# Moving the fifth transposed chunk of a fused attention behind the projections, and a fourth bank for their ring

## The chip, the cores and the metric

The kernel runs on one core of one Trainium2 chip. The metric is the device time of one execution in microseconds. A core has TensorE (matmuls, written to the eight banks of PSUM; its weight loads are shown as an engine of their own, PEld), VectorE (DVE), ScalarE (ACT), GpSimd (POOL) and SyncE (SP, which here only issues DMAs). Each engine works through its own instructions in the order of the program and is held by semaphores.

## The reference, cut to what matters

`x` has 64 blocks of 128 tokens of width 128, `ctx` 64 blocks of 77 keys. Four layers are added to `x` one after the other: an attention to `ctx` with 16 heads of width 8, a dense mixture of eight experts, a second attention to `ctx` with 16 heads of width 64, and a routed mixture that takes two of eight experts. The change is in the second attention:

```
qh, kh, vh = heads(q @ Wq), heads(k @ Wk), heads(v @ Wv)      # q = layernorm(x), k = v = ctx
dots = einsum('bhid,bhjd->bhij', qh, kh) * 64 ** -0.5
attn = softmax(where(mask, -max, dots), -1)
out  = einsum('bhij,bhjd->bhid', attn, vh) -> (b, n, h * d)
x    = x + out @ Wo + bo
```

## The kernel before, in words

`build` (L2292) calls the four layers in turn. The second attention is `fused_attention` (L743 to L1236). It multiplies the weights beforehand: `A[h] = Wk[h] Wq[h]^T` and `VW[h] = Wv[h] Wo[h]` (`weights`, eight pieces, L927, L946, L1029, L1127). So for each head the projection of the context with `A` gives "K" (128 rows, matched directly with the normalised `x`), and that with `VW` gives "V" already of the output's width 128.

The work is cut into 128 **units**: unit `n` is one block of 128 tokens and one half of the heads (8 of 16). A group is four blocks, that is eight units: first half for its four blocks, then second half (`unit`, L760). For one unit the steps are:

- `scores` (TensorE, L1168): mask and `x` times K in two banks `S`, 2 x 308 columns for eight heads of 77 keys.
- `softmax` (VectorE, L1055): maximum over keys (L1059), subtraction into `Pm` (L1063). `exponential` (ScalarE, L978). `totals` (VectorE, L1067): sum and reciprocal. `weigh` (POOL, L925): the probabilities times the reciprocal.
- `transposes` (TensorE, L1186): the 616 columns of probabilities are turned in five chunks, four of 128 columns and one of 104 (`CH`, `LASTROWS`). The four go to the first bank of `PT`, the fifth to the second.
- `turned` (ScalarE, L983): copies the four chunks (L987, 128x512) and then the fifth (L990, 104x128) from PSUM to `PTs`.
- `values` (TensorE, L1199): five matmuls with the chunks of `PTs` as weights and the rows of `VF` (V, flattened over heads and keys by a DMA through HBM, `flatten`, L890) into `Y`. Each float32 matmul is two passes with a weight load each, so ten. For the first unit of a group a matmul with the bias comes first (L1207).
- `add`, `renew` (VectorE): add `Y` to `X` after the second half, and new statistics of the row.

Beside these there are **front jobs**, which prepare what later units need: for every unit two K jobs and two V jobs, and for every group one for the normalised `x` (`xt`) and one for the context (`ct`). `schedule` (L768 to L782) lists them by slot: in slot `n` the order is K, V, K, V, and where `n % 8 == 2` `xt` and `ct` follow. `place` numbers all jobs; job `k` has bank `k % R3` of the ring `R`. TensorE may write that bank when `ring_done` says that the job `R3` before has been read out. ScalarE reads each job out: K (L969, the rounded high part), V (L975), `xt`, `ct`. For K, `xt` and `ct` VectorE then makes the low part from the same bank (L1052), and that releases it; for V ScalarE's copy does. The matmuls of the jobs and scores are three passes (`passes`, L56: high by high, high by low, low by high), the rows of L58 to L60.

A **slot** `n` is one turn of the loops. The order within it, by hand:

- TensorE (L1223): `scores(n + 1)`, `transposes(n - 1)`, the front jobs, `values(n - 1)`.
- ScalarE (L997): `turned(n - 1)`, the first front job, `exponential(n + 1)`, the other front jobs.
- VectorE (L1101): `add(n - 2)`, at `n % 8 == 0` the statistics of the next group, `softmax(n + 1)`, the first two front jobs, `totals(n + 1)`, the other front jobs, at `n % 8 == 1` the scaling of the next group, `renew(n - 2)`.
- POOL: `weigh(n + 1)`. SP: the DMAs of `flatten(n + 5)`.

The last four units have no front jobs beside them. PSUM's eight banks are `S` 2, `PT` 2, `R` 3, `Y` 1.

Of the kernel before, what the change touches and what calls it, by code (L numbers as in the profile page):

```python
# [11 lines left out]
F32 = mybir.dt.float32  # L12
# [9 lines left out]
P = 128  # L22
# [111 lines left out]
def attention(nc, const, X, MV, layer, x_in, ctx_in, mask_in, wq, wk, wv, wo, bo, signs):  # L134
# [50 lines left out]
    with ExitStack() as ctx:  # L185
# [9 lines left out]
        S = ctx.enter_context(nc.psum_tensor(tag + "S", [P, 2, 512], F32))  # L195
        PT = ctx.enter_context(nc.psum_tensor(tag + "PT", [P, 2, 512], F32))
        R = ctx.enter_context(nc.psum_tensor(tag + "R", [P, RB, 512], F32))
# [152 lines left out]
        with nc.Block() as block:  # L350
# [63 lines left out]
            def _(act):  # L414
                class do:
# [36 lines left out]
                    def transposes(u, st):  # L452
                        for cc in range(2):
                            act.wait_ge(pt_full, 2 * u + cc + 1)
                            nc.scalar.copy(PTs[:, st % 2, cc, :], PT[0:KL, cc, :]).then_inc(pt_done, 1)  # L455

# [147 lines left out]
            def _(pe):  # L604
# [12 lines left out]
                class do:  # L617
# [59 lines left out]
                    def transposes(u, st):  # L677
                        pe.wait_ge(exp_done, u + 1)
                        for cc in range(2):
                            for k in range(4):  # L680
                                last = pe.transpose(PT[0:KL, cc, k * P:(k + 1) * P], Sm[:, st % 2, 4 * cc + k, :],  # L681
                                                    const.ident[:])
# [60 lines left out]
def fused_attention(nc, const, X, MV, ctx_in, mask_in, wq_t, wk_t, wv_t, wo, bo, VS):  # L743
# [8 lines left out]
    HW = HH * KL  # L752
    NU = 2 * NB
    CH = 5
    LASTROWS = HW - (CH - 1) * P
    VB, FB, PB = 3, 7, 3
    R3 = 3
    tag = "L1_"

    def unit(n):  # L760

        g, s, j = n // 8, n // 4 % 2, n % 4
        return g, s, j, GB * g + j
# [21 lines left out]
    with ExitStack() as ctx:  # L785
        def sb(name, shape, dt=F32):
            return ctx.enter_context(nc.sbuf_tensor(tag + name, shape, dt))

        def sem(name):
            owned.append(nc.alloc_semaphore(tag + name))  # L790
            return owned[-1]

        S = ctx.enter_context(nc.psum_tensor(tag + "S", [P, 2, 512], F32))
        PT = ctx.enter_context(nc.psum_tensor(tag + "PT", [P, 2, 512], F32))
        R = ctx.enter_context(nc.psum_tensor(tag + "R", [P, R3, 512], F32))
        Y = ctx.enter_context(nc.psum_tensor(tag + "Y", [P, 512], F32))

# [17 lines left out]
        Pm = sb("Pm", [P, PB, HW])  # L815
        PTs = sb("PTs", [P, 2, CH, P])
# [17 lines left out]
        hi_done = sem("hi_done")  # L834
        ring_done = [sem(f"ring_done{i}") for i in range(R3)]
        vs_out = [sem(f"vs_out{i}") for i in range(VB)]
# [9 lines left out]
        pt_done = sem("pt_done")  # L846
# [12 lines left out]
        def wait_released(eng, *keys):  # L859

            last = {}
            for key in keys:
                k = place[key]
                last[k % R3] = max(last.get(k % R3, 0), k // R3 + 1)
            for bank, count in last.items():
# [5 lines left out]
        with nc.Block() as block:  # L871
# [72 lines left out]
            @block.scalar  # L944
            def _(act):
                def weights(i):  # L946
                    act.wait_ge(made, i + 1)
                    dst = (A if i < 4 else VW)[0][:, i % 4 * 4:i % 4 * 4 + 4, :]
                    nc.scalar.copy(dst.rearrange("p h d -> p (h d)"), R[:, i % R3, :]).then_inc(w_hi, 1)

                def front(key):
                    k = place[key]
                    bank = k % R3
                    act.wait_ge(ring_full, k + 1)
                    if key[0] == "xt":
                        g = key[1]
                        if g >= 2:
                            act.wait_ge(s_full, 8 * (g - 1))
                        nc.scalar.copy(xT[0][:, g % 2, :], R[:, bank, :]).then_inc(hi_done, 1)
                    elif key[0] == "ct":  # L960
                        g = key[1]
                        if g >= 2:
                            act.wait_ge(ring_full, place["v", 8 * (g - 2) + 7, 1] + 1)
                        nc.scalar.copy(cT[0][:, g % 2, :], R[:, bank, 0:GB * KL]).then_inc(hi_done, 1)
                    elif key[0] == "k":
                        half, h = key[1:]
                        if half >= 2:
                            act.wait_ge(s_full, 4 * (half - 1))
                        nc.scalar.copy(K[0][:, half % 2, :, h * KL:(h + 1) * KL],  # L969
                                       R[:, bank, 0:GB * KL].rearrange("p (b k) -> p b k", k=KL)).then_inc(hi_done, 1)  # L970
                    else:
                        n, q = key[1:]
                        if n >= VB:
                            act.wait_ge(vs_out[n % VB], 16 * (n // VB))
                        nc.scalar.copy(VR[:, n % VB, 512 * q:512 * (q + 1)], R[0:KL, bank, :]  # L975
                                       ).then_inc(ring_done[bank], 1)

                def exponential(n):  # L978
                    act.wait_ge(sub_done, n + 1)
                    p = Pm[:, n % PB, :]  # L980
                    nc.scalar.activation(p, p, ACT.Exp).then_inc(exp_done, 1)

                def turned(n):  # L983
                    if n >= 2:
                        act.wait_ge(val_done, n - 1)
                    act.wait_ge(pt_full, 2 * n + 1)
                    nc.scalar.copy(PTs[:, n % 2, 0:CH - 1, :].rearrange("p c q -> p (c q)"), PT[:, 0, :]  # L987
                                   ).then_inc(pt_done, 1)
                    act.wait_ge(pt_full, 2 * n + 2)
                    nc.scalar.copy(PTs[0:LASTROWS, n % 2, CH - 1, :], PT[0:LASTROWS, 1, 0:P]).then_inc(pt_done, 1)  # L990

                for i in range(8):
                    weights(i)
                for key in fronts[-1]:
                    front(key)
                exponential(0)
                for n in range(NU):  # L997
                    todo = list(fronts.get(n, ()))
                    if n:
                        turned(n - 1)  # L1000
                    if todo:
                        front(todo.pop(0))
                    if n + 1 < NU:
                        exponential(n + 1)
                    for key in todo:
                        front(key)
                turned(NU - 1)

            @block.vector
            def _(dve):  # L1010
# [18 lines left out]
                def weights(i):  # L1029
                    W = A if i < 4 else VW  # L1030
                    hi, lo = [w[:, i % 4 * 4:i % 4 * 4 + 4, :].rearrange("p h d -> p (h d)") for w in W]
                    dve.wait_ge(w_hi, i + 1)
                    nc.vector.tensor_tensor(lo, R[:, i % R3, :], hi.bitcast(F32), ALU.subtract).then_inc(w_lo, 1)

# [91 lines left out]
            def _(pe):  # L1126
# [59 lines left out]
                def transposes(n):  # L1186
                    pe.wait_ge(p_done, n + 1)
                    if n:
                        pe.wait_ge(pt_done, 2 * n - 1)
                    for c in range(CH - 1):  # L1190
                        last = pe.transpose(PT[:, 0, c * P:(c + 1) * P], Pm[:, n % PB, c * P:(c + 1) * P],  # L1191
                                            const.ident[:])
                    last.then_inc(pt_full, 1)
                    if n:
                        pe.wait_ge(pt_done, 2 * n)
                    pe.transpose(PT[0:LASTROWS, 1, 0:P], Pm[:, n % PB, (CH - 1) * P:HW], const.ident[:]
                                 ).then_inc(pt_full, 1)

                def values(n):  # L1199
                    g, s, j, b = unit(n)  # L1200
                    pe.wait_ge(vf_loaded[n % FB], 32 * (n // FB + 1))
                    before = GB * g + s * j
                    if before:
                        pe.wait_ge(x_done, before)
                    pe.wait_ge(pt_done, 2 * n + 2)
                    if s == 0 and j == 0:
                        pe.matmul(Y[:], const.ident[:], bo_all[:].unsqueeze(1).to_broadcast([P, GB, P]),  # L1207
                                  start=True, stop=False, skip_group_check=True)
                    for c in range(CH):
                        rows = P if c < CH - 1 else LASTROWS  # L1210
                        last = pe.matmul(Y[:, j * P:(j + 1) * P], PTs[0:rows, n % 2, c, :], VF[0:rows, n % FB, c, :],  # L1211
                                         start=False, stop=s == 1 and c == CH - 1, skip_group_check=True)
                    last.then_inc(val_done, 1)
# [9 lines left out]
                for n in range(NU):  # L1223
                    if n + 1 < NU:
                        scores(n + 1)
                    if n:
                        transposes(n - 1)
                    for key in fronts.get(n, ()):
                        front(key)
                    if n:  # L1230
                        values(n - 1)
                transposes(NU - 1)
                values(NU - 1)

        nc.clear_and_free_semaphores(owned)
# [1128 lines left out]
```

## Time and profile before

| what | us |
|---|---|
| median of 3 runs | 2607.44 |
| lowest, highest run | 2594.34, 2610.66 |
| the profiled execution | 2599.7 |
| its span | 2597.6 |

The second attention lies between about 1146 and 1916 us of the span, its slots from about 1192 us. In the rows further on, times are in us from the start of the span unless a column says ns. A row of the timeline is one instruction, or several of a kind merged (`x10`): start, duration, engine, line of the kernel, operation, output and inputs, and in brackets the idle time of the engine before it and what ended it. Ends of TensorE's matmuls are modelled, so neighbours overlap; their starts are to be compared. `L_` stands before the names of this attention's tiles. "PE" are the matmuls and "PEld" their weight loads.

### The profile page before, as it was taken

The numbers are of one execution on the slowest core, as the hardware profiler recorded it, in microseconds if no ns is written. First come the engines' busy times: TensorE is split into PE (matmuls) and PEld (weight loads), VectorE is DVE, ScalarE is ACT, GpSimd is POOL, SyncE is SP. The second block draws the span as 40 slices with busy tenths as digits, with TensorE's granted clock in tenths as the row PEclk, the third lists the DMA queues.
The fourth block names the chain that finished last, engine by engine and source line by source line (L and its number), as shares of the span: only waits on it lengthen the run. The fifth ranks groups of instructions, "written<-read, shape, count | busy, mean of one in ns | idle before, by whom it ended". The sixth has DMA issues, their size and how long they took to land. (4 is left out here: it accounts for less than half of the span.)

```text
span 2597.6 us, 38872 instructions
## 1 busy us (share of the span) xinstructions
PE 2113.3 (81%) x12582; PEld 1759.2 (68%) x12582; DVE 1691.6 (65%) x3663; ACT 1199.3 (46%) x2260; POOL 722.2 (28%) x820
## 2 busy tenths in 40 slices
PE   5988998898578899978999999999980008999992
PEld 5888888887366677757888888888860006777771
DVE  6666666665577877755777777777773005777775
ACT  3555555553333444435555555555540004655551
POOL 3211221220314300001222222222244772444341
PEclk9998999998789999988999999999995558999996
DMA  1000000000098300013444444444401115666665
GB/s 29 14 14 6 13 13 6 13 3 1 25 142 205 113 0 0 0 37 106 118 117 117 117 115 122 112 122 113 119 27 33 52 52 195 210 206 215 198 218 194
DMA packets 291947, 228.11 MB, mean 88 GB/s; under 512 B 29589, under 2 KB 268697, under 8 KB 286624
## 3 DMA queue, kind: packets, MB, share of 16 engines
q1 hardware_dynamic: 282720, 209.44, 29.4%
q0 software_dynamic: 9088, 16.94, 1.9%
q8 instruction: 72, 1.18, 0.2%
q14 instruction: 67, 0.55, 0.1%
HBM read 141.87 MB, written 86.27 MB: 88 GB/s over the span
## 5 line engine op out<-in xcount | busy, mean ns | idle before, releaser
L928 POOL TENSOR_TENSOR L_Pm<-L_Pm,L_inv 128x616 f32<-128x616 f32 x128 | 155.8, 1217 | 548.5 <-DVE L_inv L1072 548.5
L2244 ACT ACTIVATE E_G<-E_U,E_B 128x512 f32<-128x512 f32 x256 | 176.6, 691 | 224.7 <-PE E_U L60 223.9
L701 PE MATMUL L_R<-L_V,L_PTs 77*128 77x72 f32 x2048 | 249.8, 276 | 0.0
L701 PEld LDWEIGHTS L_R<-L_V,L_PTs 77*128 77x128 f32 x2048 | 247.5, 195 | 2.8
L1928 POOL DMA_INDIRECT slots_out<-E_YS,E_XI x156 | 167.0, 1070 | 249.6 <-DVE E_YS L1961 206.6
L58 PE MATMUL E_Y<-E_GP,E_W 128*128 128x512 f32 x412 | 175.4, 426 | 47.5 <-DVE E_GP L2220 36.8
L987 ACT COPY L_PTs<-L_PT 128x512 f32<-128x512 f32 x128 | 75.2, 587 | 293.0 <-PE L_PT L1191 293.0
L397 POOL CAST L_kbd<-L_kst 32x308 fp32r<-32x308 f32 x256 | 112.4, 439 | 343.9 <-DVE L_kst L529 332.3
L2220 DVE TENSOR_TENSOR E_GP<-E_G,E_GP 128x512 fp32r<-128x512 f32 x256 | 189.7, 741 | 8.8
L1946 DVE SCALAR_TENSOR_TENSOR E_G<-E_U,E_BI,E_SL 128x512 f32<-128x512 f32 x156 | 117.1, 750 | 115.0 <-ACT E_SL L1996 93.3
L455 ACT COPY L_PTs<-L_PT 77x512 f32<-77x512 f32 x256 | 138.2, 583 | 95.1 <-PE L_PT L681 92.7
L1059 DVE TENSOR_REDUCE L_top<-L_S 128x8 f32<-128x616 f32 x128 | 102.2, 799 | 118.5 <-PE L_S L60 118.5
L449 ACT ACTIVATE L_Sm<-L_Sm 128x616 f32<-128x616 f32 x128 | 91.8, 717 | 189.5 <-DVE L_Sm L550 189.5
L1211 PEld LDWEIGHTS L_Y<-L_VF,L_PTs 128*128 128x128 f32 (+1 forms) x1280 | 161.0, 191 | 26.0 <-issue 14.3
L1996 ACT ACTIVATE E_SL<-E_U,E_BI 128x512 f32<-128x512 f32 x156 | 107.5, 689 | 142.2 <-PE E_U L60 77.5
L2029 PE MATMUL E_T<-ident,E_XI 128*128 128x128 f32 x156 | 24.2, 279 | 180.9 <-DMA E_BI<-L_ffn_bias 180.9
L1211 PE MATMUL L_Y<-L_VF,L_PTs 128*128 128x128 f32 (+1 forms) x1280 | 164.5, 275 | 5.3 <-ACT L_PTs L990 5.3
L59 PE MATMUL E_Y<-E_GP,E_W 128*128 128x512 f32 x412 | 163.2, 396 | 0.0
L60 PE MATMUL E_Y<-E_GP,E_W 128*128 128x512 f32 x412 | 162.7, 395 | 0.0
L2218 DVE CAST E_GP<-E_G 128x512 fp32r<-128x512 f32 x256 | 120.8, 472 | 51.6 <-ACT E_G L2244 49.5
L58 PEld LDWEIGHTS E_Y<-E_GP,E_W 128*128 128x128 f32 x412 | 77.8, 189 | 110.9 <-DVE E_GP L2220 51.1
L681 PE MATMUL L_PT<-ident,L_Sm 128*77 128x128 f32 x1024 | 150.6, 295 | 2.5 <-ACT L_Sm L449 1.6
(266 smaller groups left out, 5890.3 us busy)
## 6 DMA issues: line engine op xcount, KB each, us to landing
E_W<-weight_parts SPq DMA_DIRECT2D x39, 1024.0 KB, 6.0
values_flat<-L_VR SPq DMA_DIRECT2D x128, 308.0 KB
L_VF<-values_flat SPq DMA_DIRECT2D x128, 256.0 KB
E_W<-weight_parts SPq DMA_DIRECT2D x39, 512.0 KB, 6.7
slots_in<-E_blank SPq DMA_DIRECT2D x1, 10140.0 KB, 86.5
E_XI<-slots_in SPq DMA_DIRECT2D x39, 260.0 KB, 2.8
E_YI<-slots_out SPq DMA_DIRECT2D x16, 512.0 KB, 6.3
L_VF<-values_flat SPq DMA_DIRECT2D x128, 52.0 KB
```

The costliest lines, as they stand in the source:

```text
L58: nc.tensor.matmul(out, left[0], right[0], start=start, stop=False)
L59: nc.tensor.matmul(out, left[0], right[1], start=False, stop=False)
L60: return nc.tensor.matmul(out, left[1], right[0], start=False, stop=stop)
L455: nc.scalar.copy(PTs[:, st % 2, cc, :], PT[0:KL, cc, :]).then_inc(pt_done, 1)
L681: last = pe.transpose(PT[0:KL, cc, k * P:(k + 1) * P], Sm[:, st % 2, 4 * cc + k, :], const.ident[:])
L701: last = pe.matmul(R[:, bank, k * VW:(k + wide) * VW], PTs[:, st % 2, slot // 4, slot % 4 * P:(slot % 4 + 1) * P], V[:, par, j, head:head ...
L928: nc.gpsimd.tensor_tensor(p, p, inv[:, n % PB].unsqueeze(2).to_broadcast([P, HH, KL]), ALU.mult).then_inc(p_done, 1)
L1211: last = pe.matmul(Y[:, j * P:(j + 1) * P], PTs[0:rows, n % 2, c, :], VF[0:rows, n % FB, c, :], start=False, stop=s == 1 and c == CH - 1, ...
L1928: nc.gpsimd.indirect_dma_start(prep.YD, bass.IndirectOffsetOnAxis(ap=XI[:, i % XB, j, P:P + 1].bitcast(U32), axis=0), YS[i % 2][:, j, :], ...
L2218: nc.vector.tensor_copy(GP[0][:, c % 4, :], G[:, c % 4, :]).then_inc(h_done, 1)
L2220: nc.vector.tensor_tensor(GP[1][:, c % 4, :], G[:, c % 4, :], GP[0][:, c % 4, :].bitcast(F32), ALU.subtract).then_inc(l_done, 1)
L2244: nc.scalar.activation(G[:, c % 4, :], U[:, c % 4, :], ACT.Gelu, bias=B1[:, c:c + 1]).then_inc(g_done, 1)
```

## The change

The ring of projections gets a fourth bank, and `PT` is cut to one. The fifth transposition goes to the first columns of that one bank. It is therefore taken out of `transposes` into `last_transpose`, which TensorE runs after the front jobs and before `values`, and which waits until ScalarE has copied the four chunks. On ScalarE the copy of the fifth chunk becomes `turned_rest`, at the end of the slot, after all front jobs. In `values` the wait for that copy is moved from before the first chunk to before the fifth; `transposes` waits for both copies of the unit before instead of the first.

```diff
-    R3 = 3
+    R3 = 4
...
-        PT = ctx.enter_context(nc.psum_tensor(tag + "PT", [P, 2, 512], F32))
+        PT = ctx.enter_context(nc.psum_tensor(tag + "PT", [P, 512], F32))
...
                     act.wait_ge(pt_full, 2 * n + 1)
-                    nc.scalar.copy(PTs[:, n % 2, 0:CH - 1, :].rearrange("p c q -> p (c q)"), PT[:, 0, :]
+                    nc.scalar.copy(PTs[:, n % 2, 0:CH - 1, :].rearrange("p c q -> p (c q)"), PT[:]
                                    ).then_inc(pt_done, 1)
+
+                def turned_rest(n):
                     act.wait_ge(pt_full, 2 * n + 2)
-                    nc.scalar.copy(PTs[0:LASTROWS, n % 2, CH - 1, :], PT[0:LASTROWS, 1, 0:P]).then_inc(pt_done, 1)
+                    nc.scalar.copy(PTs[0:LASTROWS, n % 2, CH - 1, :], PT[0:LASTROWS, 0:P]).then_inc(pt_done, 1)
...
                     for key in todo:
                         front(key)
+                    if n:
+                        turned_rest(n - 1)
                 turned(NU - 1)
+                turned_rest(NU - 1)
...
                 def transposes(n):
                     pe.wait_ge(p_done, n + 1)
                     if n:
-                        pe.wait_ge(pt_done, 2 * n - 1)
+                        pe.wait_ge(pt_done, 2 * n)
                     for c in range(CH - 1):
-                        last = pe.transpose(PT[:, 0, c * P:(c + 1) * P], Pm[:, n % PB, c * P:(c + 1) * P],
-                                            const.ident[:])
+                        last = pe.transpose(PT[:, c * P:(c + 1) * P], Pm[:, n % PB, c * P:(c + 1) * P], const.ident[:])
                     last.then_inc(pt_full, 1)
-                    if n:
-                        pe.wait_ge(pt_done, 2 * n)
-                    pe.transpose(PT[0:LASTROWS, 1, 0:P], Pm[:, n % PB, (CH - 1) * P:HW], const.ident[:]
+
+                def last_transpose(n):
+                    pe.wait_ge(pt_done, 2 * n + 1)
+                    pe.transpose(PT[0:LASTROWS, 0:P], Pm[:, n % PB, (CH - 1) * P:HW], const.ident[:]
                                  ).then_inc(pt_full, 1)
...
-                    pe.wait_ge(pt_done, 2 * n + 2)
...
                     for c in range(CH):
                         rows = P if c < CH - 1 else LASTROWS
+                        if c == CH - 1:
+                            pe.wait_ge(pt_done, 2 * n + 2)
...
                     for key in fronts.get(n, ()):
                         front(key)
                     if n:
+                        last_transpose(n - 1)
                         values(n - 1)
                 transposes(NU - 1)
+                last_transpose(NU - 1)
                 values(NU - 1)
```

## Rows read from the trace of the kernel before

**Rows 1.** Windows: stretch, its length, busy time (count) by engine, clock, DMA.

```profile
core 0: us, PE busy (x) PEld busy (x) DVE busy (x) ACT busy (x) POOL busy (x), PEclk, DMA share, GB/s
550.00:600.00 50.00, 44.28 (x341) 41.40 (x341) 34.82 (x90) 25.26 (x47) 8.03 (x17) 0.93 0.00 0
...
1400.00:1450.00 50.00, 48.77 (x324) 40.91 (x324) 36.61 (x81) 27.94 (x65) 12.95 (x11) 1.00 0.43 118
...
1893.00:1914.00 21.00, 15.72 (x123) 13.99 (x122) 12.30 (x25) 7.39 (x16) 5.72 (x5) 1.00 0.11 31
```

**Rows 2.** Waits of the weight loads, 1200 to 1880 us: total, times, longest.

```profile
PEld L_R L58 <- DVE L_K L1052: 46.2, 121, 2.4
```

**Rows 3.** Timeline of TensorE's matmuls in one ordinary slot.

```profile
1404.75 0.30 PE L60 MATMUL L_R<-L_cT,L_A 128*128 128x308 f32 x1
1405.12 0.46 PE L58 MATMUL L_R<-L_VW,L_cT 128*77 128x512 f32 x1
1405.42 0.40 PE L59 MATMUL L_R<-L_VW,L_cT 128*77 128x512 f32 x1
...
1405.88 1.27 PE L1211 MATMUL L_Y<-L_VF,L_PTs 128*128 128x128 f32 x10
1407.00 0.30 PE L1181 MATMUL L_S<-L_mb,ident_bf 128*128 128x308 bf16 x1
```

**Rows 4.** Timeline of ScalarE in the same slot.

```profile
1403.48 0.59 ACT L987 COPY L_PTs<-L_PT 128x512 f32<-128x512 f32 x1 [2.16 <-PE L_PT L1191]
1403.97 0.27 ACT L990 COPY L_PTs<-L_PT 104x128 f32<-104x128 f32 x1
...
1404.66 0.72 ACT L981 ACTIVATE L_Pm<-L_Pm 128x616 f32<-128x616 f32 x1
1405.29 0.57 ACT L975 COPY L_VR<-L_R 77x512 f32<-77x512 f32 x1
1405.75 0.42 ACT L969 CAST L_K<-L_R 128x308 fp32r<-128x308 f32 x1
1406.08 0.58 ACT L975 COPY L_VR<-L_R 77x512 f32<-77x512 f32 x1
```

**Rows 5.** Timeline of VectorE in the same slot.

```profile
1402.99 0.80 DVE L1059 TENSOR_REDUCE L_top<-L_S 128x8 f32<-128x616 f32 x1 [1.54 <-PE L_S L60]
1403.83 0.80 DVE L1063 TENSOR_TENSOR L_Pm<-L_S,L_top 128x616 f32<-128x616 f32 x1
```

**Rows 6.** Timeline in a slot with `n % 8 == 2`: ScalarE's first V, TensorE's `xt`.

```profile
1393.29 0.57 ACT L975 COPY L_VR<-L_R 77x512 f32<-77x512 f32 x1
...
1393.91 0.66 PE L1147 MATMUL L_R<-ident,L_xn 128*128 128x128 f32 x4
```

**Rows 7.** Timeline in a slot with `n % 8 == 0`: second V, next scores.

```profile
1382.59 0.59 ACT L975 COPY L_VR<-L_R 77x512 f32<-77x512 f32 x1
...
1383.47 0.30 PE L1181 MATMUL L_S<-L_mb,ident_bf 128*128 128x308 bf16 x1
```

**Rows 8.** Timeline, slots with `n % 8` of 1 (bias) and 2.

```profile
1387.69 1.02 PE L1207 MATMUL L_Y<-L_bo_all,ident 128*128 128x512 f32 x2
...
1391.00 0.80 DVE L1059 TENSOR_REDUCE L_top<-L_S 128x8 f32<-128x616 f32 x1 [0.18 <-PE L_S L60]
...
1394.08 0.58 ACT L975 COPY L_VR<-L_R 77x512 f32<-77x512 f32 x1
...
1396.33 0.30 PE L1181 MATMUL L_S<-L_mb,ident_bf 128*128 128x308 bf16 x1
```

**Rows 9.** Timeline of the first slot without front jobs, near the end.

```profile
1895.41 0.27 ACT L990 COPY L_PTs<-L_PT 104x128 f32<-104x128 f32 x1
1895.80 1.19 PEld L1211 LDWEIGHTS L_Y<-L_VF,L_PTs 128*128 128x128 f32 x10 [1.10 <-issue]
...
1896.10 0.72 ACT L981 ACTIVATE L_Pm<-L_Pm 128x616 f32<-128x616 f32 x1 [0.42 <-DVE L_Pm L1063]
...
1897.02 0.30 PE L1181 MATMUL L_S<-L_mb,ident_bf 128*128 128x308 bf16 x1
```

## The prediction

> **What bounds the kernel now.** I read the page first, then the windows of the second attention, then the waits of TensorE's weight loads, then one loop turn ("slot") instruction by instruction on three engines. In the windows the reader sees TensorE nearly full in this stage, busy 48.8 of 50 us at granted clock 1.00, which is 2.4 GHz, with VectorE and ScalarE far from full [rows 1]. So TensorE's gaps are what can be won. The waits show one that repeats: the first weight load of a value projection waits 121 times, 46.2 us in all, for VectorE's low part of a K projection [rows 2]. That is the ring of three banks: the fourth projection of a slot (second V) needs the bank of the first (first K).
>
> In the slot [rows 3]: the last K pass starts at 1404.75. Passes of 308 columns follow each other by 0.14 us, so the second V would start at 1404.89 and its second pass, 0.23 us on, at 1405.12. That pass starts at 1405.42. The ring costs 0.30 us in each of some 122 slots, 36.6 us.
>
> TensorE's order is not the only loop here. In the same slot VectorE's maximum waits 1.54 us for the scores' end; the subtraction behind it ends at 1404.63 [rows 5] and ScalarE's exponential starts at 1404.66 [rows 4]. Behind it ScalarE runs first V (1405.29), second K (1405.75), second V (1406.08), closely packed: each starts before the one ahead of it has ended, by 0.09 to 0.11 us. So the time of ScalarE's evictions in a slot is fixed by the end of the slot's scores, not by when TensorE makes the projections.
>
> **The change part by part.**
>
> *Ring of four.* A front job now waits for the job four back: the same job of the slot before, done long ago. Gain 0.30 us per slot if nothing else is late.
>
> *Fifth transposition behind the projections.* The same instructions are issued, 0.11 us of TensorE moved, none added. Its new wait, for the first four chunks' copy, is over at 1403.48 + 0.59 = 1404.07 [rows 4], and the transposition comes more than 1 us after that: nothing, the projections hide it. The next unit's transpositions now wait for both copies of the unit before; these belong to an earlier slot, with a whole scores group between: nothing. SP's and POOL's queues get no new instruction and are passed by none. VectorE's wait before its subtraction needs transpositions two units old: nothing.
>
> *Fifth copy behind the evictions.* Here is the price. ScalarE's 104x128 copy stood at 1403.97, long before it was needed. It is now last in ScalarE's order, behind the second V, and TensorE's fifth values matmul waits for it; behind that matmul stand the next scores, and for those waits VectorE's maximum. So the chain scores, maximum, subtraction, exponential, three evictions, copy, fifth matmul, scores becomes a loop of its own.
>
> Its time in an ordinary slot. Second V starts at 1406.08 and lasts 0.58; with the overlap of 0.10 the copy starts at 1406.56 and, at 0.27 [rows 4], ends at 1406.83. A weight load that waited for ScalarE started 0.05 us after the eviction's end (1393.29 + 0.57, then 1393.91) [rows 6]: 1406.88. From a waiting weight load to the first scores pass ten passes took 1.22 us (1895.80 to 1897.02) [rows 9]; running freely ten take 1.12 [rows 3], 0.112 each, so the load itself is 0.10. The fifth chunk is two passes: the scores start at 1406.88 + 0.10 + 0.22 = 1407.20. Before, they start at 1407.00 [rows 3]. The slot is **0.20 us longer, not 0.30 shorter**: TensorE would be ready 0.5 us earlier and waits.
>
> By position n mod 8 of the slot, from these same steps:
> - 3, 4, 5, 6, 7: +0.20 each, 1.00.
> - 0: VectorE makes statistics first, so the evictions come later. Second V at 1382.59: copy 1383.07, end 1383.34, load 1383.39, scores 1383.71 against 1383.47 [rows 7]: +0.24.
> - 1: the values begin with a bias matmul of 1.02 us [rows 8]. It comes before the fifth chunk on TensorE and covers the copy, so here the ring's gain stands: -0.30.
> - 2: two more jobs (normalised input, context), which in ScalarE's order also stand ahead of the copy. Second V at 1394.08 [rows 8]; input at 1394.56; context 0.49 later (as the equally large copy 1403.48 to 1403.97), 1395.05; the fifth copy 0.32 later (context is as large as a K eviction, 0.42 less 0.10), 1395.37; end 1395.64, load 1395.69, scores 1396.01 against 1396.33: -0.32. But VectorE waited only 0.18 us before this slot's maximum [rows 8], and the scores now come 0.30 earlier: it is 0.1 late. -0.22.
>
> Eight slots: 1.00 + 0.24 - 0.30 - 0.22 = +0.72; fifteen such groups +10.8 us. The last slots: two odd ones -0.1 together; then four units without projections, in which the copy now stands behind the exponential: 1896.10 + 0.63 = 1896.73, end 1897.00, scores at 1897.37 against 1897.02 [rows 9], +0.35 each, 1.4 us. The weights' prologue is bound by TensorE's own passes and not by banks: nothing. **Sum +12 us.** The profiled execution took 2599.7 us (span 2597.6), so 2612. That execution lies 8 us under the median of the three runs, 2607.4, and inside their spread.
>
> *Bounds.* Not shown in the trace of before: a fifth matmul that waits with four done ahead of it. Below: load latency nothing, the load's own time 0.07 (as from 1405.12 to 1405.42 less 0.23 [rows 3]) and ScalarE 0.02 quicker into the second V: 0.10 less per late slot, sum near +2, 2602. Above: the same semaphore's other case, 1895.41 + 0.27 to 1895.80, shows 0.12 instead of 0.05 [rows 9], and the copy without overlap behind the eviction is 0.10 later: 0.17 more, with 95 or so late slots and those at 2 some 18 us, 2630. I take 0.05, since the wait stands alone at its load, as in rows 6, while in rows 9 the load has two other waits with it.
>
> The Trainium skill ("Perfetto Trace Analysis", Identifying Performance Opportunities, on consistent bubbles) says that a gap that recurs on the engine that should be saturated can mean too few buffers for the next tile. The trace agrees as to the cause: 46.2 us behind one bank [rows 2]. By that rule alone the fourth bank would give all 36.6 us back; the sum above says that ScalarE's order takes them.
>
> **The rivals.**
>
> *The gain stands (faster).* If the fifth copy is not late, each of 122 slots loses 0.30 us: 2599.7 - 36.6 = 2563. For it: TensorE is the fullest engine and the ring its largest wait. Against it: the copy would have to be at TensorE by 1406.77 - 0.30 = 1406.47 (fifth chunk's place now, eight passes after 1405.88, less the gain), and second V alone occupies ScalarE until 1406.66. It decides at 0.4 us. Chance 0.09.
>
> *The clock falls (slower).* TensorE's idle time becomes one gap of about 0.5 us per slot where it was 0.3. In the first attention, with TensorE idle 5.7 of 50 us, the granted clock is 0.93 [rows 1], a mean of 1.2 and 2.4 GHz. If the second attention came to 0.93, its 710 us would lose 7%, 50 us: 2662. It decides at the point where these gaps are enough for the lower level. Against it: the last units idle 5.3 of 21 us, 0.9 us at a time, at clock 1.00 [rows 1]. Chance 0.06. The Trainium skill ("TensorE: Matmul & The Clock Gate", A second HAM failure mode: psum-queue depth-cycling) tells of short idles between groups of matmuls, from cycling through PSUM banks, that made the clock swing; the rows named here speak against it for this stage.
>
> *The wait costs its upper bound (slower).* Everything as forecast, but with 0.12 us of latency and no overlap: 2630, at the limit of what tells. Chance 0.08, half of it beyond the limit.
>
> **How the numbers follow.** Forecast 0.77, the three rivals 0.09, 0.06 and 0.08. About 1% (26 us) is what a measurement tells from no change. Faster by over 1% is the first rival, 0.09. Slower by over 1% is the second and half the third, 0.10, and 0.01 for a mix: 0.11. The rest, 0.80, is within 1%. The likeliest case's own range is 2602 to 2630; with the runs' own spread (2594 to 2611 before, that is 8 us to either side) I give 2594 to 2632.
>
> **What would show it.** Right: the wait of a V projection's weight load for VectorE is gone; a new wait of the values' weight load for ScalarE's 104x128 copy, about 95 to 110 times and 0.4 to 0.5 us each; ScalarE's copy directly behind the second V; ordinary slots near 5.55 us instead of 5.35, slots at 1 near 5.9 instead of 6.2; clock 1.00. Wrong: slots at 5.05 us with TensorE unbroken (first rival), a granted clock under 1.00 in this stage (second), or the ring's wait still there.

## The result and the profile after

In 20 runs each, the changed kernel takes 2609.65 us and the kernel before 2603.39 us (medians); the ratio is 1.0023, 95% interval 1.0014 to 1.0033. So the change costs 6 us, 0.2%: the forecast's direction, and about half of the 12 us forecast. The two profiled executions differ by more (spans 2597.6 and 2610.5 us), but 7.5 us of that lie ahead of the second attention, in code that is the same in both: its first matmul starts at 1159.07 and at 1166.60.

The waits of TensorE's weight loads, 1200 to 1890 us of the changed kernel (total, times, longest), answer to [rows 2]:

```profile
PEld L_Y L1217 <- ACT L_PTs L992: 49.1, 105, 0.7
PEld L_Y L1217 <- issue: 7.2, 30, 0.2
PEld L_S L1186 <- DVE L_Pm L1068: 3.6, 2, 2.0
```

The wait of 46.2 us at the ring is gone, and one of 49.1 us has come: the values' fifth matmul for ScalarE's copy (now L992). An ordinary slot shows it on TensorE, to set beside [rows 3]. First the weight loads:

```profile
1421.81 0.14 PEld L58 LDWEIGHTS L_R<-L_VW,L_cT 128*77 128x77 f32 x1
...
1422.64 0.97 PEld L1217 LDWEIGHTS L_Y<-L_VF,L_PTs 128*128 128x128 f32 x8
1424.05 0.30 PEld L1217 LDWEIGHTS L_Y<-L_VF,L_PTs 104*128 104x128 f32 x2 [0.43 <-ACT L_PTs L992]
```

And the matmuls of that slot:

```profile
1421.81 0.30 PE L60 MATMUL L_R<-L_cT,L_A 128*128 128x308 f32 x1
1421.95 0.39 PE L58 MATMUL L_R<-L_VW,L_cT 128*77 128x512 f32 x1
...
1424.37 0.30 PE L1186 MATMUL L_S<-L_mb,ident_bf 128*128 128x308 bf16 x1
```

The second V follows the second K after 0.14 us, without a gap. Eight of the ten values passes run, then the ninth's load waits 0.43 us. ScalarE in the same slot, beside [rows 4]:

```profile
1420.67 0.59 ACT L987 COPY L_PTs<-L_PT 128x512 f32<-128x512 f32 x1 [2.21 <-PE L_PT L1196]
...
1421.84 0.72 ACT L981 ACTIVATE L_Pm<-L_Pm 128x616 f32<-128x616 f32 x1 [0.27 <-DVE L_Pm L1068]
1422.47 0.56 ACT L975 COPY L_VR<-L_R 77x512 f32<-77x512 f32 x1
1422.93 0.41 ACT L969 CAST L_K<-L_R 128x308 fp32r<-128x308 f32 x1
1423.24 0.59 ACT L975 COPY L_VR<-L_R 77x512 f32<-77x512 f32 x1
1423.72 0.27 ACT L992 COPY L_PTs<-L_PT 104x128 f32<-104x128 f32 x1
```

The copy ends at 1423.99 and the load starts at 1424.05, 0.06 later; the scores start 0.32 after the load. And the loop closes on VectorE, whose maximum still waits for these scores, as in [rows 5]:

```profile
1420.18 0.80 DVE L1064 TENSOR_REDUCE L_top<-L_S 128x8 f32<-128x616 f32 x1 [0.85 <-PE L_S L60]
```

The clock, beside [rows 1], in the windows of the changed kernel:

```profile
1192.00:1900.00 708.00, 675.81 (x4462) 572.37 (x4461) 510.67 (x1148) 392.55 (x898) 179.63 (x153) 1.00 0.43 118
```

Slots by their position in the group of eight, in us from the end of one slot's scores to the end of the next, means of 14 or 15 slots in the profiled executions (the last two columns are versions of the next section):

| position | before | forecast | after | copy earlier | behind exponential |
|---|---|---|---|---|---|
| 3, 4, 5, 7 (mean) | 5.34 | 5.54 | 5.53 | 5.06 | 5.03 |
| 6 | 5.49 | 5.69 | 5.53 | 5.38 | 5.43 |
| 0 | 5.58 | 5.82 | 5.83 | 5.53 | 5.05 |
| 1 | 6.20 | 5.90 | 5.89 | 5.89 | 5.90 |
| 2 | 6.67 | 6.45 | 6.35 | 5.81 | 5.90 |
| eight slots | 45.29 | 46.01 | 45.73 | 42.83 | 42.40 |

### The profile page after: what moved, and what is told of

It is laid out like the page before. It is cut to its first block and busy times, and to the rows that moved or that the text cites. A ratio compares the mean times of both kernels' runs of the same rounds, so it can differ in the third digit from the quotient of the medians.

```text
span 2610.5 us, 38835 instructions
## 1 busy us (share of the span) xinstructions
PE 2111.6 (81%) x12581; PEld 1766.9 (68%) x12582; DVE 1686.1 (65%) x3663; ACT 1195.1 (46%) x2260; POOL 723.8 (28%) x820
## 5 line engine op out<-in xcount | busy, mean ns | idle before, releaser
L1217 PE MATMUL L_Y<-L_VF,L_PTs 128*128 128x128 f32 (+1 forms) x1280 | 193.2, 284 | 30.5 <-ACT L_PTs L992 30.5
```

## The experiments

The theory: ScalarE's order has made a loop (scores, maximum, subtraction, exponential, evictions, copy, fifth matmul) that is longer than TensorE's work. The rival: TensorE is held by something else in the new order, the later transposition or the split values, and the copy is only what the trace names.

**The copy one place earlier.** On ScalarE, in the changed kernel:

```diff
-                    for key in todo:
+                    for i, key in enumerate(todo):
+                        if n and i == 2:
+                            turned_rest(n - 1)
                         front(key)
-                    if n:
+                    if n and len(todo) <= 2:
                         turned_rest(n - 1)
```

> The changed kernel, with ScalarE's copy of the fifth chunk one place earlier: behind the second K and ahead of the second V. Theory (ScalarE's order makes the loop): the copy then starts where the second V did, 3.10 us behind the scores' end, and ends at 3.37; TensorE is ready for the fifth matmul at about 3.45. The values' wait for ScalarE is gone, ordinary slots take 5.05 us instead of 5.53, the whole is some 40 us under the kernel before: 2560 to 2570. Rival (the later transposition or the split values hold TensorE, and ScalarE's copy is only what the trace names): ordinary slots stay at 5.3 us or more and the whole stays at 2600 or above.

2560.35 us, ratio to the kernel before 0.9847 (0.9819 to 0.9876). One instruction of 0.27 us, moved past one of 0.59, takes 46 us from the changed kernel (1.0023 less 0.9847, of 2602). ScalarE in an ordinary slot:

```profile
1389.49 0.41 ACT L969 CAST L_K<-L_R 128x308 fp32r<-128x308 f32 x1
1389.80 0.27 ACT L992 COPY L_PTs<-L_PT 104x128 f32<-104x128 f32 x1
1389.96 0.59 ACT L975 COPY L_VR<-L_R 77x512 f32<-77x512 f32 x1
```

The waits of its weight loads for the copy:

```profile
PEld L_Y L1219 <- ACT L_PTs L992: 7.8, 18, 0.5
```

105 waits have become 18, in the slots at position 0 and the last units. The rival falls: the transposition and the split values are as they were.

**Three banks.** The changed kernel with `R3 = 3`.

> The changed kernel with three banks in the ring instead of four. Theory: ordinary slots stay at 5.53 us, because ScalarE's loop is longer than TensorE with the ring's wait; only the slots at positions 1 and 2, where nothing waits for the copy or the ring's gain stood, lose 0.3 us each, so 9 us more than the changed kernel, about 2619. Rival (the fourth bank gains 0.30 us in every slot, and the new order costs 0.5): every slot 0.30 longer, 36 us more, 2645.

2622.4 us, ratio 1.0079 (1.0055 to 1.0103). Ordinary slots take 5.53 us, as with four banks; those at 1 and 2 take 6.25 and 6.74 instead of 5.89 and 6.35, 0.36 and 0.39 more where 0.3 were expected. The whole is 14.6 us over the changed kernel (1.0079 less 1.0023), not 9, and far from the rival's 36; in the profiled executions the very first slot, which no expectation counted, adds 1.15 us of it (5.82 instead of 4.67). The weight loads, where the ring's wait is back at full size:

```profile
PEld L_R L58 <- DVE L_K L1057: 49.1, 116, 0.7
```

A wait of 0.4 us per slot that costs nothing in ordinary slots: TensorE waits earlier in the slot instead of later, for the same end. The trace names no wait for the copy here: what is left of it, some 0.1 us (the ten values passes take 1.25 us instead of 1.12), lies under the weight load before it.

**The copy's order alone.** The kernel before, with two banks for the chunks, three for the ring and the transposition in its old place:

```diff
+                def turned_rest(n):
                     act.wait_ge(pt_full, 2 * n + 2)
...
                     for key in todo:
                         front(key)
+                    if n:
+                        turned_rest(n - 1)
...
-                    pe.wait_ge(pt_done, 2 * n + 2)
+                    pe.wait_ge(pt_done, 2 * n + 1)
...
+                        if c == CH - 1:
+                            pe.wait_ge(pt_done, 2 * n + 2)
```

> The kernel before (two banks for the transposed chunks, ring of three, the fifth transposition in its old place), with only ScalarE's copy of the fifth chunk moved behind the front jobs and the wait for it moved to the fifth matmul. Theory: the price alone, as in the ring of three: ordinary slots 5.53, about 2619. Rival (the price comes from the transposition's new place or from the shared bank): as the kernel before, 2603.

2612.74 us, ratio 1.0050 (1.0032 to 1.0068), ordinary slots 5.53 us. The interval is 8 to 18 us, and the profiled slots, 46.26 per group of eight instead of 45.29, give 15 us; the expected 2619 is at its upper end, and the rival's 2603 is outside it. The order alone lengthens the ordinary slot by all of the 0.19 us. Without the ring's gain at positions 1 (6.13) and 2 (6.67), the whole loses more than the changed kernel does.

**A second copy.** The changed kernel with the copy issued twice, the first into a tile `spare`.

> The changed kernel with one more copy of the fifth chunk on ScalarE ahead of the real one, into a tile that nobody reads. Theory: the copy stands in the loop, so every slot that waits for it grows by what a small copy holds ScalarE, 0.15 to 0.17 us: ordinary slots 5.69, about 100 slots, 15 us more than the changed kernel, 2625. Rival (ScalarE has room and TensorE sets the slot): 0 to 2 us more, 2610.

2626.33 us, ratio 1.0090 (1.0065 to 1.0116), 17 us over the changed kernel (1.0090 less 1.0023), ordinary slots 5.69. ScalarE's rows show the price of the extra instruction, 0.16 us, and the slot grows by just that:

```profile
1415.03 0.28 ACT L993 COPY L_spare<-L_PT 104x128 f32<-104x128 f32 x1
1415.19 0.28 ACT L994 COPY L_PTs<-L_PT 104x128 f32<-104x128 f32 x1
```

**The copy behind the exponential.** The changed kernel with `turned_rest(n - 1)` directly after `exponential(n + 1)`, and on TensorE:

```diff
-                    for key in fronts.get(n, ()):
+                    todo = list(fronts.get(n, ()))
+                    for key in todo[:2]:
+                        front(key)
+                    if n:
+                        last_transpose(n - 1)
+                    for key in todo[2:]:
                         front(key)
                     if n:
-                        last_transpose(n - 1)
                         values(n - 1)
```

> The changed kernel with the fifth transposition behind the second front job on TensorE and its copy directly behind the exponential on ScalarE. Theory (the copy has only to end before TensorE's fourth chunk, in the slots with statistics too): ordinary slots 5.05 as with the copy one place earlier; in the slots at position 0, where VectorE starts late, the copy no longer comes behind the second K, so 5.1 instead of the 5.53 seen there: 6 to 8 us under that version, about 2553. Rival (the earlier copy pushes the projections' evictions back by 0.15 us, and something waits for these): ordinary slots 5.2, no better than 2560.

2553.91 us, ratio 0.9824 (0.9797 to 0.9850), the lowest of all; the interval overlaps that of the first version, so that it is the faster of the two is not shown by the times. The slots show it where expected: 5.05 at position 0 instead of 5.53. The rival holds in a small part: positions 2 and 6 are 0.09 and 0.05 us longer than in the first version, and at 6 the scores wait for VectorE's low part of a K projection (second row below), which ends 3.88 us behind the slot's scores instead of 3.83. What is late next, in its weight loads:

```profile
PEld L_Y L1217 <- issue: 7.2, 30, 0.2
PEld L_S L1186 <- DVE L_K L1057: 6.1, 15, 0.4
PEld L_Y L1217 <- ACT L_PTs L992: 1.7, 4, 0.4
```

TensorE is busy 49.5 of 50 us there, in the windows:

```profile
1400.00:1450.00 50.00, 49.49 (x344) 43.09 (x343) 39.25 (x92) 29.59 (x68) 14.15 (x12) 1.00 0.45 125
```

**The earlier copy with three banks.** The first version with `R3 = 3`.

> The copy one place earlier (behind the second K, ahead of the second V), but with a ring of three banks. Theory: ScalarE's loop no longer binds, so the ring's wait is what is left: ordinary slots back at 5.35, as in the kernel before, 2600 to 2606. So the fourth bank is worth 40 us where the copy is early, and nothing in ordinary slots where it is late. Rival (the gain of the earlier copy does not need the bank): ordinary slots near 5.05, 2565.

2605.47 us, ratio 1.0024 (1.0010 to 1.0039), ordinary slots 5.39 us. The ring's wait is back and now sets the end:

```profile
PEld L_R L58 <- DVE L_K L1059: 48.3, 117, 0.7
```

So the same wait of 0.4 us per slot is worth nothing in ordinary slots and 14.6 us in the whole with the late copy, and some 46 us in the whole (ratios 1.0024 and 0.9847) with the early one. The ordinary slots are 0.05 longer than those of the kernel before. There the fifth transposition was issued ahead of the ring's wait and hidden by it, here behind it, where it takes 0.11 us. Against that, the ring's wait ends 0.06 us sooner: VectorE's low part of the first K ends 2.06 us behind the slot's scores, in the kernel before 2.12. The two together make the 0.05; neither was tried by itself.

## Why the prediction was right, point by point

- *The ring's gain* stood in its size and place: TensorE's projections run without a gap, and with the copy early the ordinary slot falls from 5.34 to 5.04 or 5.05 at positions 4, 5 and 7, the 0.30 forecast. It needs both the bank and an early copy, as the runs with three banks show.
- *The price of the copy's place* was the right step. Ordinary slots were forecast 0.20 us longer and are 0.19. The latency taken from [rows 6], 0.05, was right (0.06), and the upper bound of 0.12 from [rows 9] was not met. Positions 0 and 1 came as forecast, +0.26 and -0.31.
- *Position 2 was mis-sized* by 0.10: -0.32 instead of -0.22. The step was VectorE's delay into this slot, forecast as 0.1 us; the maximum starts 0.02 to 0.06 later behind the scores than in other slots. That is half of the miss; the other half stays open.
- *The sum* was about twice what came. It was +0.44 per group instead of +0.72, so +6.6 us for fifteen groups instead of +10.8. The last units came out 0.33 to 0.35 us longer each (forecast 0.35), 1.0 us over the three whose slots end with scores. One term was missing: the very first slot of the attention fell from 7.13 to 4.67 us. Its wait at the ring was 2.44 us, the longest of [rows 2], and the prediction has no term for it. 6.6 + 1.0 - 2.5 gives the 5.2 us by which the profiled executions differ from the end of the first scores to the end of the last (712.9 and 718.1 us). Without that slot the change would have cost some 8 us.
- *The time agrees better than the change in it*, and that is luck: the forecast of 2612 starts from the profiled 2599.7, which is 3.7 us under the median of the kernel before, and this makes up for more than half of the 6 us that the sum has too many.
- *The rivals.* The gain did not stand, as the copy came 0.4 us late, the point named for it. The clock stayed at 1.00, as a mean over 708 us, with gaps of 0.43 us in every ordinary slot. The upper bound of the wait was not paid.
- *Position 6 was mis-sized*, the largest miss: +0.20 forecast, +0.04 measured. This slot was 0.15 us longer than its neighbours already, because the next group's scores wait for the low part of the last K. In the kernel before, VectorE's row of that part:

```profile
1417.06 0.42 DVE L1052 TENSOR_TENSOR L_K<-L_R,L_K 128x308 fp32r<-128x308 f32 x1
```

And the first weight load of those scores:

```profile
1417.82 0.10 PEld L1181 LDWEIGHTS L_S<-L_mb,ident_bf 128*128 128x128 bf16 x1
```

The part ends at 1417.48, and the load comes 0.34 us later. The trace of the kernel before does not name this wait; those of the two versions with an early copy do, 15 times each, once per group (5.1 us in all in the first, 6.1 in the one behind the exponential, shown above). That end, like the end of ScalarE's copy, stands at a fixed distance behind the slot's own scores: 3.83 us before the change and after it. So the two waits overlap and only the longer one counts; the forecast added them.

## What to carry to other kernels

When a wait on a full engine is taken away, work out the next loop before counting the gain: add up the chain through the engines that look idle, in their program order, from the last event that is fixed. An engine at 55% (ScalarE, 392.6 of 708 us) can set the pace by the order of its instructions alone; a small eviction that something waits for belongs ahead of the large ones that nothing waits for yet. And a wait's size in the trace is not its worth: the ring's wait of 0.4 us per slot was worth nothing in an ordinary slot and 15 us in the whole, or 46 us, depending on what ended next.

## What the runs showed of the hardware that was not expected

An instruction that is added to ScalarE's closely packed order costs less than its own time: the second copy lasts 0.28 us and lengthens the slot by 0.16, since it starts 0.12 us before the one ahead ends. A wait and a copy did not add either: where two waits both hang on the scores' end, the slot at position 6 paid 0.04 us for a price of 0.19 elsewhere.

The granted clock did fall once among these slots, in the kernel before. In the first slot TensorE's weight load waits 2.44 us at the ring, and behind that the clock is at 0.50, the lower of its two levels:

```profile
1199.98 0.14 PEld L58 LDWEIGHTS L_R<-L_VW,L_cT 128*77 128x77 f32 x1 [2.44 <-DVE L_K L1052]
...
1201.00:1203.00 2.00, 2.00 (x9) 1.76 (x9) 0.67 (x3) 0.67 (x2) 1.22 (x1) 0.50 0.87 254
```

The ring of three with the late copy has a wait of 2.45 us at the same place, its clock stays at 1.00 there, and its first slot takes 5.82 us instead of 7.13. So about 1.3 of the 2.46 us by which the first slot became shorter go with this fall of the clock, which the same wait does not always bring.
